# Finer stages and a rewritten order of work in a fused spherical-harmonic, delta-rule attention and ternary feed-forward kernel

### Which function is being tuned?

```python
# token part: x (32, 256, 257, 2) -> h (32, 256, 256*2), cut
x = x * sqrt_eig                       # per degree and order
z = einsum(x, pct)                     # Legendre sum over degrees, one table per order (257 orders)
h = irfft(z)                           # real inverse transform over the orders
# attention, 1 head, D = 512, over 256 tokens
y = layernorm(h)
q, k, v = (silu(causal_conv4(y @ W.T)) for W in (Wq, Wk, Wv))
beta, g = sigmoid(y @ Wb.T), -exp(A_log) * softplus(y @ Wa.T + dt_bias)
# per token: S = S*exp(g); S += k (v - k S) beta; o = q S  (q, k with unit norm)
o = rmsnorm(o) * silu(y @ Wg.T)
h = h + o @ Wo.T
# feed-forward, 1408 wide; weights become -1, 0 or 1 times the mean |w| of their group of 128
y = layernorm(h)
h = h + (silu(y @ ternary(Wgate).T) * (y @ ternary(Wup).T)) @ ternary(Wdown).T
```

### What was edited?

The stages are cut finer. `k`, `q` and `v` become two stages each (`k0`, `k1`, ...), with the silu of each a stage of its own (`sk`, `sq`, `sv`; the squares move from `sq` to `ss`); `h` becomes `h0` and `h1`; the layer norms are split into statistics (`dft1`, `ln`) and scaling (`nx`, `ny`); the gates into `ba` and `bb`; the output's scale into `oa` and `og`; the decayed Gram matrices into `gk` and `gq`; the correction by block 0's state (`r`) and the halo corrections (`cr`) stand alone. The whole order is new. Unit 1 reads z into `w_tok1` instead of `z_tok`, with a semaphore for each pair, and its load no longer waits for unit 0's norm. The instructions are otherwise the same.

```diff
-EARLY_DOWN, EARLY_QUANT = 4, 22
+EARLY_DOWN = 4
...
-LOAD = "L " * 8 + "setup " + "L m " * EARLY_QUANT + "L " * (H_STEPS - 8 - EARLY_QUANT)
-UNIT_0 = """a a a a z.0 a a a a L a a a a L L dft0.0 dft1.0 L L xt.0 L a k.0 ba.0 L a q.0 decay.0 L a v.0 L a sv.0
-sq.0 kk.0 L qk.0 L vt.0 L norm.0 gram.0 z.1 L lb.0 gate0.0 L t0.0 gate1.0"""
-UNIT_1 = """a ct1.0 L tct1.0 a ct2.0 dft0.1 tct2.0 dft1.1 ct3.0 L tct3.0 L a ct4.0 L tct4.0 xt.1 L k.1 ct5.0 ba.1 tct5.0 L q.1 L a ct6.0
-decay.1 tct6.0 L v.1 L w0.0 w1.0 L sv.1 o.0 L sq.1 kk.1 L qk.1 L ot.0 L norm.1 gram.1 h.0 L vt.1 L lb.1 L gate0.1 L t0.1 z.2 ln.0 gate1.1"""
-UNIT_2 = """yt.0 ct1.1 m tct1.1 ct2.1 m tct2.1 m dft0.2 ct3.1 dft1.2 tct3.1 ct4.1 tct4.1 m F xt.2 ct5.1 k.2 tct5.1 ba.2 q.2 ct6.1 decay.2
-tct6.1 F v.2 w0.1 w1.1 m sv.2 m o.1 F sq.2 kk.2 qk.2 m norm.2 gram.2 ot.1 F d m vt.2 z.3 lb.2 h.1 m gate0.2 F d t0.2 m gate1.2"""
-UNIT_3 = """ct1.2 F d tct1.2 dft0.3 ct2.2 dft1.3 tct2.2 F d ct3.2 F d tct3.2 m xt.3 ct4.2 k.3 tct4.2 ln.1 ba.3 q.3 ct5.2 decay.3 F d m tct5.2
-v.3 ct6.2 F d tct6.2 sv.3 w0.2 w1.2 m F d o.2 sq.3 kk.3 qk.3 norm.3 gram.3 yt.1 ot.2 F d vt.3 lb.3 h.2 gate0.3 F d t0.3 gate1.3"""
-SOLVE_3 = """F d ct1.3 ln.2 F d tct1.3 ct2.3 F d tct2.3 F d ct3.3 F d tct3.3 F d ct4.3 F d tct4.3 F d ct5.3 F d tct5.3 yt.2 F d ct6.3 F d tct6.3 w0.3 w1.3
-F d o.3 F d ot.3 F d h.3 F d ln.3"""
-END = "F d " * 5 + "yt.3 " + "F d " * 11 + "E d d d"
+ORDER = """
+m m L L setup L L L L L m L m L L L m L m m L m L L m L L m L m L m L L m m m L L m L L L m m a L L L m m a m L L a L a z.0 a a a
+a dft0.0 a L a dft1.0 a L z.1 nx.0 a a L L xt.0 m k0.0 ba.0 a L k1.0 bb.0 q0.0 a q1.0 L decay.0 L sk.0 L v0.0 sq.0 v1.0 sv.0 L
+ss.0 kk.0 L L a L vt.0 norm.0 qk.0 L gq.0 L gk.0 t0.0 gate1.0 ct1.0 cr.0 lb.0 L tct1.0 ct2.0 dft0.1 tct2.0 L a dft1.1 nx.1 a
+gate0.0 L ct3.0 tct3.0 xt.1 ct4.0 L tct4.0 k0.1 k1.1 ct5.0 ba.1 a q0.1 bb.1 tct5.0 L q1.1 L sk.1 v0.1 L ct6.0 decay.1 a sq.1 cr.1
+L tct6.0 v1.1 oa.0 w1.0 w0.0 L o.0 L og.0 ss.1 L kk.1 L qk.1 ot.0 norm.1 L lb.1 gk.1 L h0.0 m L L gq.1 t0.1 h1.0 sv.1 ln.0 L vt.1
+L gate0.1 ct1.1 ny.0 z.2 gate1.1 tct1.1 yt.0 ct2.1 m m tct2.1 dft0.2 dft1.2 ct3.1 tct3.1 F nx.2 ct4.1 m tct4.1 xt.2 F ct5.1 ba.2
+k0.2 k1.2 tct5.1 sk.2 bb.2 q0.2 q1.2 ct6.1 decay.2 tct6.1 v0.2 F v1.2 w1.1 w0.1 m o.1 sq.2 kk.2 qk.2 oa.1 ss.2 sv.2 og.1 m norm.2
+gk.2 gq.2 m gate0.2 m gate1.2 F ot.1 m lb.2 vt.2 r.2 h0.1 m h1.1 d d z.3 t0.2 d ct1.2 F tct1.2 ln.1 dft0.3 dft1.3 ct2.2 F tct2.2
+nx.3 F ct3.2 d F tct3.2 xt.3 m d ct4.2 m k0.3 tct4.2 ba.3 bb.3 d k1.3 q0.3 decay.3 q1.3 sk.3 v0.3 ct5.2 d tct5.2 F ct6.2 v1.3 sq.3
+tct6.2 d m F w1.2 w0.2 F sv.3 oa.2 o.2 qk.3 ny.1 ss.3 kk.3 og.2 yt.1 norm.3 lb.3 d gate1.3 gq.3 gk.3 ot.2 gate0.3 F h1.2 F h0.2 d
+t0.3 F d ct1.3 vt.3 ln.2 tct1.3 F d ct2.3 F d ny.2 d tct2.3 F d ct3.3 F tct3.3 F ct4.3 d F tct4.3 d F d ct5.3 F yt.2 r.3 d tct5.3
+F d ct6.3 d tct6.3 F w1.3 w0.3 F o.3 oa.3 d og.3 F d d ot.3 F F d h0.3 F h1.3 ln.3 d F d F d ny.3 F d F yt.3 d d F F d d F d F F d
+F d F d d F d F F d F d E d d d
+"""
...
         def load_z(u):
-            if u:
+            if block_of(u):
                 job_filled(act, "norm", u - 1)
-            if block_of(u):
                 legendre_over(act)
...
-                act.dma_start(z_in[:, 2 * e:2 * e + 2, :], view[e].rearrange("x c n k -> x c (n k)")).then_inc(sems["z_loaded"], 16)
+                act.dma_start(z_in(u)[:, 2 * e:2 * e + 2, :], view[e].rearrange("x c n k -> x c (n k)")).then_inc(z_loaded[pair_of(u)], 16)
...
-        def layer_norm(tile, ready, k, names, free, i):
-            n_stats, n_mom, n_mean, n_sq, n_m2, n_var, n_rstd, n_out = names
+        def spread(tile, ready, k, names, i):
+            n_stats, n_mom, n_mean, n_sq, n_m2, n_var = names
...
-            free()
+
+        def normed(tile, kind, k, n_rstd, n_out, i):
+            xn_free(dve, kind, i)
             after(dve, n_rstd, i)
```

More of the change, by code:

```diff
@@ L73, in schedule @@
+t0.3 F d ct1.3 vt.3 ln.2 tct1.3 F d ct2.3 F d ny.2 d tct2.3 F d ct3.3 F tct3.3 F ct4.3 d F tct4.3 d F d ct5.3 F yt.2 r.3 d tct5.3
+F d ct6.3 d tct6.3 F w1.3 w0.3 F o.3 oa.3 d og.3 F d d ot.3 F F d h0.3 F h1.3 ln.3 d F d F d ny.3 F d F yt.3 d d F F d d F d F F d
+F d F d d F d F F d F d E d d d
+"""
 def schedule():
     counted = dict(L=0, a=0, m=0, F=0, d=0)
-    out = []
-    for word in " ".join((LOAD, UNIT_0, UNIT_1, UNIT_2, UNIT_3, SOLVE_3, END)).split():
+    out, ended = [], 0
+    for word in ORDER.split():
@@ L81, in schedule @@
                 out.append((f"g{f}", r))
-            if counted["F"]:
+            unended = counted["F"] > ended
+            if unended:
                 out.append((f"e{fb}", rb))
+                ended += 1
             if word == "F":
@@ L86, in schedule @@
                 counted["F"] += 1
-            if rb >= 0:
+            if unended:
                 out.append((f"x{fb}", rb))
@@ L111, in schedule @@
         assert at["yt", r] < at["g0", r] and (r == 0 or at[f"u{FC - 1}", r - 1] < at["yt", r]), r
-    users = [(s, i) for s, i in out if s in ("dft0", "xt", "ln", "yt")]
+    users = [(s, i) for s, i in out if s in ("dft0", "xt", "ny", "yt")]
     for (s, i), (s2, i2) in zip(users[::2], users[1::2]):
-        assert i == i2 and (s, s2) in (("dft0", "xt"), ("ln", "yt")), (s, i, s2, i2)
+        assert i == i2 and (s, s2) in (("dft0", "xt"), ("ny", "yt")), (s, i, s2, i2)
     return out
@@ L134, in before @@
     return u - PAIRS
-STAGE_JOBS = {n: [f"{n}{i}" for i in range(2)] for n in ("xt", "k", "q", "v", "vt", "r", "o", "ot", "h", "yt")}
-STAGE_JOBS.update({n: [n] for n in ("dft0", "dft1", "ba", "norm", "decay", "kk", "qk", "gate0", "gate1", "t0", "w0", "w1")})
+STAGE_JOBS = {n: [f"{n}{i}" for i in range(2)] for n in ("xt", "vt", "r", "o", "ot", "yt")}
+STAGE_JOBS.update({n: [n] for n in ("dft0", "dft1", "ba", "norm", "decay", "kk", "qk", "gate0", "gate1", "t0", "w0", "w1", "h0", "h1",
+                                    "k0", "k1", "q0", "q1", "v0", "v1")})
 STAGE_JOBS.update({f"{c}{lv}": [f"{c}{lv}"] for c in ("ct", "tct") for lv in range(1, LEVELS)})
@@ L142 @@
 STAGE_JOBS["m"] = ["wt"]
-STAGE_JOBS["vt"] += ["r0", "r1"]
 def bank_table():
@@ L153, in bank_table @@
         for job in STAGE_JOBS.get(stage, []):
-            if job in ("r0", "r1") and not block_of(i):
-                continue
             if stage == "m":
@@ L172 @@
 PLACE = bank_table()
-PER = dict(z_loaded=32, odd=TT, stats=TT, moments=2, mean=1, gap_sq=1, m2=1, var_e=1, rstd=1, xn=TT, xt_hi=2,
+PER = dict(odd=TT, stats=TT, moments=2, mean=1, gap_sq=1, m2=1, var_e=1, rstd=1, xn=TT, xt_hi=2,
            tap1=12, taps=30, halo=3, silu_k=1, silu_q=1, silu_v=1, corr_mul=3, corr=3,
@@ L366, in sequence @@
     stored = sem("out_stored")
+    z_loaded = [sem(f"z_loaded{i}") for i in range(PAIRS)]
     def a_slot(which, c):
@@ L397, in h_tile, with z_in @@
         return h_of[u][:, j, :]
+    def z_in(u):
+        return (w_of[1] if u == 1 else z_tok)[:, :, :].rearrange("p t x -> p (t x)").rearrange("p (c x) -> p c x", c=DC)
     def yt_of(r):
@@ L535, in dft @@
             job = f"dft{i}"
-            after(pe, "z_loaded", u)
+            pe.wait_ge(z_loaded[pair_of(u)], 32 * (block_of(u) + 1))
             bank_free(pe, job, u)
@@ L539, in dft @@
                 for c in range(2 * e, 2 * e + 2):
-                    mm = nc.tensor.matmul(bank(job, u)[:, sl(e * T, T)], z_in[:, c, sl(i * P, P)],
+                    mm = nc.tensor.matmul(bank(job, u)[:, sl(e * T, T)], z_in(u)[:, c, sl(i * P, P)],
                                           dft_sb[:, c, :], start=(c == 2 * e), stop=(c == 2 * e + 1))
@@ L567, in ba_job, with channels @@
             mm.then_inc(full("ba", u), 1)
-        def channels(which, u):
-            if u == 0:
+        def channels(job, u):
+            which, i = job[0], int(job[1])
+            if u == 0 and i == 0:
                 pe.wait_ge(raw_read, DC * (A_ORDER.index(which) + 1))
[L572 to L582, removed]
+            if which == "k" and i == 0:
+                job_emptied(pe, "xt0", u)
+            bank_free(pe, job, u)
+            for oc in range(2):
+                first = which == "k" and i == 0 and oc == 0
+                mm = pairs(bank(job, u)[:, sl(oc * T, T)], columns(a_weights(which), sl((2 * i + oc) * P, P)),
+                           [lambda c, b=b: xt_pair(b, u)[:, c] for b in XT], DC,
+                           second_half=(lambda: job_emptied(pe, "xt1", u)) if first else None)
+            mm.then_inc(full(job, u), 1)
         def gate_job(n, u):
@@ L638, in vt, with r_job @@
                 mm.then_inc(full(job, u), 1)
-            if block_of(u):
[L640 to L644, removed]
+        def r_job(u):
+            job_emptied(pe, "kk", u)
+            for n in range(TT):
+                bank_free(pe, f"r{n}", u)
+                nc.tensor.matmul(bank(f"r{n}", u)[:, :], per_field(nt[:, :])[:, n, P:2 * P], w_of[before(u)][:, n, :],
```

(128 more changed lines are left out.)

1 line of the change is left out of this document (removed).

### What did one profiled run look like?

The page is one execution under the profiler, slowest core; times in us unless marked ns, Lnnn a source line. Parts: engine busy times, 40 slices in busy tenths (PEclk is TensorE's granted clock), DMA queues, the critical chain, the costliest instruction groups (busy, mean ns, idle before and its releaser), DMA issues.

```text
span 654.3 us, 12478 instructions; the slowest of 8 cores (646.8 to 654.3 us)
## 1 busy us (share of the span) xinstructions
PE 502.7 (77%) x4788; PEld 376.1 (57%) x4788; DVE 338.4 (52%) x847; ACT 296.9 (45%) x822; POOL 228.7 (35%) x310
## 2 busy tenths in 40 slices
PE   0465666552698989898778689977898889999796
PEld 0354444441487678665667475766684567556563
DVE  2204554522566245532657776568635556457675
ACT  0024444421347324542437735535643446556673
POOL 2003444432204310052420467440344345436564
PEclk9999555656799789799679989988999979999899
DMA  8999999999867985594100101000000000000000
GB/s 264 326 333 321 330 336 321 332 328 303 247 224 251 309 263 173 164 321 138 48 17 3 32 17 65 2 1 1 2 2 0 33 2 1 33 0 2 2 34 33
DMA packets 23547, 91.78 MB, mean 140 GB/s; under 512 B 3840, under 2 KB 10368, under 8 KB 15168
## 3 DMA queue, kind: packets, MB, share of 16 engines
q1 hardware_dynamic: 16432, 74.73, 35.2%
q0 software_dynamic: 4240, 13.90, 6.6%
q10 hardware_dynamic: 2816, 2.36, 1.2%
HBM read 86.78 MB, written 4.19 MB: 139 GB/s over the span
## 4 chain that ended last, share of the span: by engine, by line
PE 46%; DMA 18%; DVE 14%; issue 7%; ACT 7%; POOL 5%; SPq 1%; ACTq 0%; DVEq 0%; POOLq 0%
DMA table<-in_table 18%; PE bank L517 13%; PE bank L712 8%; PE bank L231 7%; PE bank L726 4%; PE bank L540 3%; PE bank L619 3%; DVE acc_u L1233 2%; ACT acc_u L941 2%; POOL acc_u L1330 2%; POOL hid_lo L1335 1%; PE bank L663 1%; DVE stats L1038 1%; PE bank L651 1%; PE bank L661 1%
## 5 line engine op out<-in xcount | busy, mean ns | idle before, releaser
L231 PE MATMUL bank<-table,x_scaled 128*32 128x128 f32 x2048 | 101.8, 358 | 56.7 <-DMA table<-in_table 43.3
L231 PEld LDWEIGHTS bank<-table,x_scaled 128*32 128x32 f32 x2048 | 78.2, 142 | 73.3 <-issue 71.5
L1341 POOL DMA_DIRECT2D w_raw<-in_w_all x49 | 27.4, 559 | 187.4 <-DVE w_below L1023 99.7
L712 PE MATMUL bank<-yt_hi,w_ternary 128*128 128x256 f16 x264 | 65.8, 290 | 10.8 <-DVE wd_lo L1032 3.7
L712 PE MATMUL bank<-yt_lo,w_ternary 128*128 128x256 f16 x264 | 65.7, 290 | 0.0
L239 ACT ACTIVATE z_stage<-bank 128x512 f32<-128x512 f32 x32 | 19.1, 595 | 100.4 <-PE bank L231 100.3
L1330 POOL TENSOR_TENSOR acc_g<-acc_g 128x256 f32<-128x256 f32 x44 | 37.0, 841 | 75.0 <-DVE acc_g L1233 74.8
L1233 DVE SCALAR_TENSOR_TENSOR acc_g<-bank,w_scale,acc_g 128x256 f32<-128x256 f32 x88 | 38.5, 479 | 37.6 <-ACT acc_g L941 37.5
L517 PE MATMUL bank<-xt_hi,wa_hi 128*128 128x256 f16 x192 | 53.9, 281 | 2.3 <-DVE xt_lo L1073 2.3
L517 PE MATMUL bank<-xt_lo,wa_hi 128*128 128x256 f16 x192 | 53.8, 280 | 0.0
L517 PE MATMUL bank<-xt_hi,wa_lo 128*128 128x256 f16 x192 | 53.7, 280 | 0.0
(11 more groups left out here) (208 smaller groups left out, 1186.7 us busy)
## 6 DMA issues: line engine op xcount, KB each, us to landing
table<-in_table SPq DMA_DIRECT2D x64, 1024.0 KB, 8.6
w_raw<-in_w_all POOLq DMA_DIRECT2D x53, 256.0 KB, 7.8
x_in<-in_x SPq DMA_DIRECT2D x1, 2056.0 KB, 11.4
z_tok<-z ACTq DMA_DIRECT2D x8, 256.0 KB, 4.8
out<-h SPq DMA_DIRECT2D x8, 256.0 KB, 2.2
z<-z_stage SPq DMA_DIRECT2D x112, 16.0 KB
dft_sb<-in_dft SPq DMA_DIRECT2D x1, 512.0 KB, 20.5
eig<-in_sqrt_eig SPq DMA_DIRECT2D x1, 257.0 KB, 3.1
```

Source lines behind the costliest of these rows:

```text
L231: mm = self.nc.tensor.matmul(out, flat[:, j, m * R:m * R + GROUP], table[:, i, j, :], start=(j == 0 and m > 0), stop=(j == J - 1), tile_po ...
L712: mm = nc.tensor.matmul(bank(job, r)[:, sl(at * T, T)], wt[:, n, sl(c * P, P)], y[:, c, :], start=not last, stop=last)
L1341: pool.dma_start(raw_of(kind, i), w_all[A_PIECES + i if kind == "m" else i]).then_inc(raw_loaded[n % RAW_RING], 16)
```

### How long did it take before?

| | before |
|---|---|
| time | 658.35 us (657.82 to 658.88) |
| the profiled execution | 656.3 us, span of the slowest core 654.3 us |
| spans of the 8 cores | 646.8 to 654.3 us |
| granted TensorE clock | 0.838 to 0.869 of full speed |
| busy: TensorE, VectorE, ScalarE, GpSimd | 502.7, 338.4, 296.9, 228.7 us |
| moved by DMA | 91.78 MB |

### Faster or slower?

The edit saved 9.3% of the run time.

The new kernel takes 594.95 us (median of 11 runs, 590.69 to 596.67) where the kernel before takes 655.52 us (median of 10). The ratio is 0.9066, with a 95% interval of 0.9039 to 0.9093: 60.6 us less, 3.6 times what was forecast, and 31 us under the forecast range.

The account below looks back on a forecast made before the run. Tables and weights were taken to bound the kernel until 166 us, TensorE after; 21 us of closed idle time less 4 us at the start gave 17 us, so 658.35 - 17 = about 641 us, between 626 and 659 us.

Parts of the forecast that it names:

- Where it acts: After 166 us TensorE decides, and only its 64 us of idle time and the granted clock can move; before, nothing expected.
- the named waits: TensorE's short waits after 166 us: level solve's merges 14.3 us in six, gates' columns 5.3 us; finer stages aim at these.
- I take a third of the 64 us: Of TensorE's 64 us idle after 166 us, a third, 21 us, was expected to be closed.
- The clock: TensorE's granted clock after 166 us: said to be able to move, with no us given for it.
- subtract 4 us for the start: At the first dft, which waits 12.1 us for z: the wait may grow, costing 4 us of the gain.
- The reason given: Three Legendre steps ahead of the first dft now stand behind it: 5.8 us, of which 4 us count.
- The price of a step: Each Legendre step moved behind the first dft was taken as 1.93 us.
- The finer stages: After 166 us, split stages give VectorE other work between a request and its answer, closing short waits; no separate size.
- The other side: Bunched down-projections and steps behind the first dft open as much waiting as closed, plus 5 us: 663 us; slower by over 2% 0.08.

### Why was the prediction too small?

The forecast was a gain of 17 us, 21 us of closed waits less 4 us at the start. Measured were 594.95 against 655.52 us, ratio 0.9066.

The main cause of the measured outcome is the order of the stages from unit 0's feed-forward on. It takes away most of TensorE's waits there, and with them the stretches at half clock that followed most of them. In that tail (medians of the eight cores, from the traces, up to TensorE's last matmul) 344.1 us became 287.1 us: idle time fell from 46.5 to 9.7 us, and busy time, for the same work but for two small solve steps that now stand ahead of it, from 297.8 to 277.3 us, while the time at half clock fell from 51.2 to 6.8 us. With the new order only in the tail and the old one ahead of it, the kernel took 604.07 us (0.9182); with the new order only ahead of it, 646.49 us (0.9832).

Over the whole time from the first dft on, the medians add up so: 35.5 us less idle (63.8 to 28.3 us), 20.9 us less busy (423.4 to 402.5 us), and the first dft 5.5 us earlier. The prediction had 21 us, nothing and 4 us later for these three.

- Where it acts: right. TensorE's idle time behind the loads was the place, and the named waits went: merges of the level solve from 14.3 to 3.6 us, columns for the gates' decay from 5.3 to 0.4 us.
- "I take a third of the 64 us": the step that failed first. It had no row behind it. 35.5 of 63.8 us were closed, over half, and all of it in the tail, where it was four fifths (36.8 of 46.5 us). The waits were there one by one, 4.8 us at most and each with its place in the list; to see how many the new list resolves, each should have been looked up: what does VectorE have ahead of the answer that TensorE wants? For the longest, 4.84 us, it was a layer norm ahead of a merge of 0.40 us.
- The clock had no term in the sum. It was named, "and the granted clock, can move", and then priced at zero, though in the last 325 us of the kernel before it read 0.94 on average. It gave 15 to 20 us in the tail. The difference in busy time of 20.5 us counts the two small solve steps that left the tail. Where the tails hold the same matmuls (new order ahead of both, old tail against new tail) busy time fell from 292.2 to 277.3 us and the time at half clock from 44.4 to 6.8 us, which is 0.40 us for each us. That this is a cost of its own and no by-product was shown by filling twelve waits of the old kernel with 244 useless matmuls: it became faster, 648.99 against 657.85 us (0.985), with about 10 us less for its own matmuls.
- "subtract 4 us for the start": wrong sign. The reason given did come true: the three Legendre steps that stood ahead of the first dft now stand behind it, and the wait for z grew, from 10.7 to 15.0 us (medians). But the first dft starts at 159.2 instead of 164.7 us. In the old order those steps let the table ring take three further loads of 1,024 KB, and one or two of them were still under way on every core when the load of z was issued; it took 10.3 us to land (4.5 to 13.3 us over the cores). In the new kernel none was under way, and it took 3.2 us. The price of a step was too high as well: 1.93 us is its time at half clock, and right behind the first dft, where the steps went, two of them (64 matmuls, from 172.93 us on core 3) took 1.95 us in the kernel before. Between the first dft and the feed-forward input the new kernel does three steps more in 139.7 instead of 138.8 us, with 11.8 instead of 23.5 us at half clock. That the table loads are what held z up was read from the traces and not tried alone, and four attention weight pieces of 256 KB moved behind the first dft too; with the new order only up to the feed-forward input the first dft came at 158.6 us, with the old one there at 163.1 us.
- The finer stages: credited too much by the prediction's wording. In the old order they change nothing (656.41 us, ratio 0.9993). In the new order, closing the cuts of norms, gates and output scale costs about 9 us (604.63 us), closing all of them about 20 us (617.68 us). So two thirds of the gain are there with stages as coarse as before, and one third needs cut stages and an order that uses them.
- The other side, waits moved rather than closed: new ones did open (2.59 us before `ct3.1`, 1.16 us before `ot.1`), but few. Three waits of over 1 us remain in the tail of core 0 where there were sixteen.

What stays open: which single moves in the list matter most. Only the cut at `yt.0` and the closing of the finer stages were tried, and the effects of moves need not add up. The list also deals out the PSUM banks, so a stage's place and its bank changed together; what the banks alone are worth was not tried.

### What carries over to other kernels?

Where engines run their lists in order, price TensorE's idle time behind the loads wait by wait, and find for each what stands ahead of the answer on the engine that owes it; an independent, longer stage in that place is the one to move, or to cut between request and answer. Add the half clock behind the waits, read from the trace. Here, with the same matmuls in both tails, 35 us of closed waits brought 49 us: the busy time shrank by 0.40 us for each us no longer spent at half clock. Splitting stages pays only once something else is put into the gap.

### What did the runs show of the hardware?

TensorE's granted clock was lost and regained around single waits of 1.4 to 4.9 us within dense work: after 4.84 us idle it read 0.50 for 6 us, and 256-column matmuls then started 0.21 instead of 0.11 us apart. Not every wait had this price. In the tail of core 0 before, eleven of the sixteen waits over 1 us were followed by half clock, the shortest of them 1.41 us long, and five of 1.55 to 1.74 us were not. With the wait of 4.84 us filled in (42 matmuls; core 3, two windows of the filled kernel, the filler with what is left of the wait, and what follows):

```profile
315.80:322.20 6.40, 4.81 (x45) 4.07 (x44) 5.30 (x17) 0.00 (x0) 2.89 (x3) 1.00 0.14 41
322.20:328.20 6.00, 5.63 (x34) 4.81 (x35) 3.38 (x9) 3.32 (x14) 1.96 (x3) 0.72 0.11 31
```

The clock still falls once behind the 1.59 us that stayed open, but less: 0.72 here, against 0.55 in the same six microseconds of work in the kernel before:

```profile
330.80:336.80 6.00, 5.63 (x28) 4.96 (x29) 2.48 (x7) 2.84 (x12) 1.06 (x2) 0.55 0.01 3
```

And useless work can be worth its time: 27 us of fillers in the waits made an eight-core kernel 1.5% faster.

The two loads of z, 256 KB each, issued while two table loads of 1,024 KB and some weight pieces of 256 KB were under way on other queues, took 11.8 and 13.3 us to land, and 2.8 and 3.5 us where no table load was under way. Core 3 is the slowest of the kernel before in this; on core 0, with one table load under way, they took 4.2 and 4.5 us. Issues of z in the kernel before, core 3:

```profile
L789 ACTq DMA_DIRECT2D z_tok<-z x2: 399/443/487, 152.6 to 153.0; - x2
...
DMA to landing us min/median/max: 11.8/12.6/13.3
```

and in the new kernel, core 0:

```profile
L795 ACTq DMA_DIRECT2D z_tok<-z x2: 399/444/488, 155.8 to 156.2; - x2
...
DMA to landing us min/median/max: 2.8/3.2/3.5
```
